# The edge mask of a graph attention layer: an indirect scatter into DRAM in place of one-hot matmuls

**Trace summary.** One profiled execution on the slowest core, in us unless ns is written; L12 is line 12 of the kernel. 1 busy time (PEld: TensorE's weight loads), 2 busy tenths in 40 slices (PEclk: granted clock), 3 DMA queues, 4 the chain that ended last, 5 costly groups with the idle time before them and its releaser, 6 DMA issues.

```text
span 848.5 us, 13190 instructions
## 1 busy us (share of the span) xinstructions
PE 817.7 (96%) x4140; PEld 700.7 (83%) x4141; DVE 622.6 (73%) x1089; ACT 442.4 (52%) x684; POOL 121.1 (14%) x154
## 2 busy tenths in 40 slices
PE   4999999999999997969999999999999999999998
PEld 3898878999999996849998878777777778877886
DVE  6872985876777773668544793999999996599467
ACT  4232422346566564151433673877887885587340
POOL 3010400000000013001610011021111121011133
PEclk9999999999999999989999999999999999999999
DMA  6434481332211113240974695899999999599237
GB/s 233 152 126 135 152 306 50 125 124 75 73 52 56 70 53 100 97 166 25 336 261 157 218 389 205 292 409 397 395 393 397 396 390 373 162 375 399 79 124 273
DMA packets 50295, 182.15 MB, mean 215 GB/s; under 512 B 6524, under 2 KB 6796, under 8 KB 50084
## 3 DMA queue, kind: packets, MB, share of 16 engines
q1 hardware_dynamic: 41364, 146.52, 47.3%
q0 software_dynamic: 8896, 35.17, 11.0%
HBM read 168.01 MB, written 19.42 MB: 221 GB/s over the span
## 4 chain that ended last, share of the span: by engine, by line
PE 86%; DVE 5%; ACT 2%; DMA 2%; issue 2%; POOL 1%; POOLq 0%; DVEq 0%; SPq 0%; ACTq 0%
PE bank L1092 27%; PE bank L1094 25%; PE bank L1093 25%; PE bank L1122 3%; PE bank L1267 2%; PE bank L1207 2%; PE bank L1099 1%; PE bank L1307 1%; DMA raw<-y_dram,row_i 1%; DVE ring L685 1%; DVE ring_tail L685 1%; DVE res L1078 1%; DMA res<-x 1%; ACT ring L625 1%; POOL raw L460 1%
## 5 line engine op out<-in xcount | busy, mean ns | idle before, releaser
L685 DVE TENSOR_TENSOR ring<-raw_more,ring 128x1024 fp32r<-128x1024 f32 x132 | 152.9, 1220 | 7.8 <-ACT ring L625 7.8
L1092 PE MATMUL bank<-ring,xgT 128*128 128x512 f32 x320 | 131.3, 410 | 0.0
L625 ACT ACTIVATE ring<-raw_more 128x1024 fp32r<-128x1024 f32 x124 | 124.7, 1060 | 5.4 <-PE bank L1094 5.0
L1094 PE MATMUL bank<-ring,xgT 128*128 128x512 f32 x320 | 126.6, 396 | 0.0
L1093 PE MATMUL bank<-ring,xgT 128*128 128x512 f32 x320 | 126.5, 395 | 0.0
L1092 PE MATMUL bank<-ring,ring_tail 128*128 128x384 f32 x352 | 120.8, 343 | 0.1
L1094 PE MATMUL bank<-ring,ring_tail 128*128 128x384 f32 x352 | 117.9, 335 | 0.0
L1093 PE MATMUL bank<-ring,ring_tail 128*128 128x384 f32 x352 | 117.6, 334 | 0.0
L685 DVE TENSOR_TENSOR ring<-raw,ring 128x1024 fp32r<-128x1024 f32 x80 | 94.5, 1220 | 5.6 <-ACT ring L473 4.2
L685 DVE TENSOR_TENSOR ring_tail<-raw,ring_tail 128x1024 fp32r<-128x1024 f32 x56 | 70.7, 1268 | 30.6 <-ACT ring_tail L473 30.5
L473 ACT ACTIVATE ring_tail<-raw 128x1024 fp32r<-128x1024 f32 x56 | 58.4, 1051 | 26.5 <-PE bank L1094 23.8
(11 more groups left out here) (219 smaller groups left out, 1451.0 us busy)
## 6 DMA issues: line engine op xcount, KB each, us to landing
raw<-weights SPq DMA_DIRECT2D x140, 512.0 KB, 4.9
raw_more<-weights SPq DMA_DIRECT2D x132, 512.0 KB, 5.8
y_dram<-y_sb POOLq DMA_DIRECT2D x20, 512.0 KB, 6.6
y_dram<-x POOLq DMA_DIRECT2D x11, 512.0 KB, 11.1
res<-x SPq DMA_DIRECT2D x3, 512.0 KB, 4.0
xn_dram<-rows POOLq DMA_DIRECT2D x3, 512.0 KB, 2.9
out<-res SPq DMA_DIRECT2D x6, 256.0 KB, 4.0
bo_b<-bo SPq DMA_DIRECT2D x1, 512.0 KB, 8.7
```

The lines of the kernel that those rows point to most:

```text
L625: a.activation(hi(dst + k), raw_of(r), ACT.Copy).then_inc(hi_done, 1)
L685: return v.tensor_tensor(dst, src, f32(high), ALU.subtract)
L1092: mm(ps, l_hi, r_hi, start=start, stop=False)
L1094: return mm(ps, l_lo, r_hi, start=False, stop=stop)
```

**Old kernel.**

| what | value |
|---|---|
| time, median of 3 runs | 850.02 us (849.91 to 851.33) |
| time of the profiled execution | 850.09 us |
| its span | 848.5 us |
| TensorE busy (PE) | 817.7 us, 96% |
| VectorE busy (DVE) | 622.6 us, 73% |
| ScalarE busy (ACT) | 442.4 us, 52% |
| GpSimd busy (POOL) | 121.1 us, 14% |
| DMA | 182.15 MB, mean 215 GB/s |
| chain that ended last | PE 86%, DVE 5%, ACT 2%, DMA 2% |

**Task.**

```python
def _build_mask(edge_index, edge_type, edge_type_weights, dtype):
    src, dst = (edge_index[0], edge_index[1])
    w = jax.nn.softplus(edge_type_weights)
    mask = jnp.full((N, N), -jnp.inf, dtype=dtype)
    mask = mask.at[src, dst].set(w[edge_type - 1])
    diag = jnp.diagonal(mask)
    idx = jnp.arange(N)
    mask = mask.at[idx, idx].set(jnp.where(jnp.isneginf(diag), w[3], diag))
    return mask
...
    q = x @ wq.T + bq
    k = x @ wk.T + bk
    v = x @ wv.T + bv
    q2 = (q @ wiq.T + biq).reshape(N, H, D).transpose(1, 0, 2)
    k2 = (k @ wik.T + bik).reshape(N, H, D).transpose(1, 0, 2)
    v2 = (v @ wiv.T + biv).reshape(N, H, D).transpose(1, 0, 2)
    scores = jnp.einsum('hnd,hmd->hnm', q2, k2) * scale + mask[None]
    attn = jax.nn.softmax(scores, axis=-1)
    out = jnp.einsum('hnm,hmd->hnd', attn, v2)
```

**Modification.** The mask is kept in DRAM as a table of 384*384 rows of one number. GpSimd fills the mask tile with ABSENT and the diagonal weight, stores it to the table, and then issues 48 indirect DMAs, one for each column of 128 edges, in 12 groups of 4; each group waits until all scatters before it have landed. Then it reads the table back into the mask tile. Edges that repeat later within the same group of 512 get an index out of bounds and are skipped, so the comparison in `repeats` is up to 512 wide instead of 128, and half of the groups move from the V projections to the second V product. The softplus of the type weights moves to the start, ahead of ScalarE's first projection. The additions of `bo` stay where they were in GpSimd's program, now behind the scatters and the issue of the read-back. The one-hots, their matmuls and the decoding are gone.

```diff
-MASK_CODES = ((0, 0), (2, 1), (3, 2), (4, 3))
+WEIGHT_OF_TYPE = (3, 0, 1, 2, 3)
+SKIP = float(1 << 18)
...
+        def pid_bank(group):
+            return bank[group if group < EG // 2 else 6 + group % 2]
...
+            put(g.memset(mask[:], ABSENT))
+
+
+            def after(ins):
+
+                put(ins)
+                pool.wait_ge(c_set, n_set[0])
+
+
+            pool.wait_ge(c_set, n_set[0])
+            pool.wait_ge(w8_done, 1)
+            put(g.tensor_scalar(own_w[:], ident[:], w8[:, 3:4], None, ALU.mult))
+            for t in range(T):
+                at = mask[:, t, t * P:(t + 1) * P]
+                after(g.tensor_scalar(at, ident[:], 0.0, ABSENT, ALU.is_equal, ALU.mult))
+                after(g.tensor_tensor(at, at, own_w[:], ALU.add))
+            pool.dma_start(mask_dram.rearrange("(t p n) a -> p t (n a)", t=T, p=P), mask[:]).then_inc(mask_filled, 16)
+
+            pool.wait_ge(ecol_done, 1)
+            for kind, n in enumerate(WEIGHT_OF_TYPE):
+                dst = of_type if kind else edge_w
+                after(g.tensor_scalar(dst[:], ecol[:, 2, :], float(kind), w8[:, n:n + 1], ALU.is_equal, ALU.mult))
+                if kind:
+                    after(g.tensor_tensor(edge_w[:], edge_w[:], of_type[:], ALU.add))
+
+            pool.wait_ge(mask_filled, 16)
+            for group in range(EG):
+                pool.wait_ge(edge_at_done, group + 1)
+                if group:
+                    pool.wait_ge(edges_in, 64 * group)
+                for c in range(4 * group, 4 * group + 4):
+                    pool.indirect_dma_start(mask_dram, bass.IndirectOffsetOnAxis(edge_at[:, c:c + 1], 0), edge_w[:, c:c + 1],
+                                            None, bounds_check=NODES * NODES - 1, oob_is_err=False).then_inc(edges_in, 16)
+            pool.wait_ge(edges_in, 64 * EG)
+            pool.dma_start(mask[:], mask_dram.rearrange("(t p n) a -> p t (n a)", t=T, p=P)).then_inc(mask_in, 16)
...
+            act.wait_ge(sp_ready, 1)
+            a.activation(w_in[:, 2, :], w_in[:, 1, :], ACT.Exp).then_inc(sp_exp, 1)
+            act.wait_ge(sp_exp, 1)
+            a.activation(w_in[:, 3, :], w_in[:, 2, :], ACT.Ln, bias=1.0).then_inc(sp_ln, 1)
...
-                if i == 2 * C + 4:
-
-                    act.wait_ge(sp_ready, 1)
-                    a.activation(w_in[:, 2, :], w_in[:, 1, :], ACT.Exp).then_inc(sp_exp, 1)
-                    act.wait_ge(sp_exp, 1)
-                    a.activation(w_in[:, 3, :], w_in[:, 2, :], ACT.Ln, bias=1.0).then_inc(sp_ln, 1)
-
-
-            act.wait_ge(mask_sum, 1)
+
+
...
             dve.wait_ge(edge_in, 32)
-            step(v.tensor_copy(ecol[:], ecol_i[:]))
+            v.tensor_copy(ecol[:], ecol_i[:]).then_inc(ecol_done, 1)
+            dve.wait_ge(ecol_done, 1)
             v.scalar_tensor_tensor(out=pid[:], in0=ecol[:, 0, :], scalar=float(NODES), in1=ecol[:, 1, :],
                                    op0=ALU.mult, op1=ALU.add)
 
-            step(v.tensor_scalar(val[:], ecol[:, 2, :], 0.0, 4.0, ALU.is_equal, ALU.mult))
-            step(v.tensor_tensor(val[:], val[:], ecol[:, 2, :], ALU.add))
-
-            step(v.tensor_scalar(pw[:], pw[:], 25, None, ALU.logical_shift_left))
-            step(v.tensor_tensor(val[:], val[:], pw[:].bitcast(F32), ALU.mult))
-
-            v.tensor_scalar(ident4[:, 0, :], ident[:], 1.0, None, ALU.mult)
-            v.tensor_scalar(ident4[:, 1, :], ident[:], 4.0 * 2.0 ** (28 - 127), None, ALU.mult)
             dve.wait_ge(gate_hi, 1)
             rest(gate_r[:, 1], gate_f[:], gate_r[:, 0]).then_inc(gate_lo, 1)
+            dve.wait_ge(small_in, 80)
+            step(v.tensor_scalar(w_in[:, 1, :], w_in[:, 0, :], -1.0, None, ALU.mult))
+            v.tensor_tensor(w_in[:, 1, :], w_in[:, 0, :], w_in[:, 1, :], ALU.min).then_inc(sp_ready, 1)
 
             def repeats(group):
 
...
                     dve.wait_ge(dup_done, group)
                 for i in range(4):
                     c = 4 * group + i
-                    ins = v.scalar_tensor_tensor(out=dup_junk[:, i, :], in0=bank[group % 6][:, P * i:P * i + P],
-                                                 scalar=pid[:, c:c + 1], in1=tri[:], op0=ALU.is_equal,
+                    later = 512 - P * i
+                    ins = v.scalar_tensor_tensor(out=dup_junk[:, i, 0:later], in0=pid_bank(group)[:, P * i:512],
+                                                 scalar=pid[:, c:c + 1], in1=tri4[:, 0:later], op0=ALU.is_equal,
                                                  op1=ALU.mult, accum_out=dup[:, c:c + 1])
                 ins.then_inc(dup_done, 1)
-
-            def onehots(s):
-
-                if s >= 2:
-                    dve.wait_ge(hot_used, s - 1)
-                for i in range(4):
-                    c = 4 * s + i
-                    v.tensor_scalar(onehot[:, s % 2, i, 0, :], iota16[:], ecol[:, 0, c:c + 1], None, ALU.is_equal)
-                    ins = v.tensor_scalar(onehot[:, s % 2, i, 1, :], iota16[:], ecol[:, 1, c:c + 1],
-                                          val[:, c:c + 1], ALU.is_equal, ALU.mult)
-                ins.then_inc(hot_done, 1)
-
-            def mask_codes():
-
-                dve.wait_ge(mask_sum, 1)
-                for t in range(T):
-                    top = bank[t][:, 0:NODES]
-                    v.tensor_scalar(mk_i[t], top.bitcast(I32), 22, 7, ALU.logical_shift_right, ALU.bitwise_and)
-                    v.tensor_scalar(mask[:, t, :], top, 0.0, ABSENT, ALU.is_equal, ALU.mult).then_inc(code_done, 1)
-
-            def mask_weights(t):
-                dve.wait_ge(code_done, t + 1)
-                for code, n in MASK_CODES:
-                    step(v.tensor_scalar(mk_t[t], mk_i[t], float(code), w8[:, n:n + 1], ALU.is_equal, ALU.mult))
-                    step(v.tensor_tensor(mask[:, t, :], mask[:, t, :], mk_t[t], ALU.add))
+                dve.wait_ge(dup_done, group + 1)
+                c = slice(4 * group, 4 * group + 4)
+                v.scalar_tensor_tensor(out=edge_at[:, c], in0=dup[:, c], scalar=SKIP, in1=pid[:, c], op0=ALU.mult,
+                                       op1=ALU.add).then_inc(edge_at_done, 1)
 
             for i in range(4 * C):
-                if 2 * C + 2 <= i < 2 * C + EG // 2 + 1:
-                    onehots(2 * (i - 2 * C) - 2)
-                    onehots(2 * (i - 2 * C) - 1)
                 if i < C:
                     proj_split(V0 + i, bank[6 + i % 2], vT[:, :, i, :], bias[:, 2, i:i + 1])
                 elif i >= 2 * C:
...
                     dst, b = (qT, 0) if n < K0 else (kT, 1)
                     proj_split(n, bank[6 + n % 2], dst[:, :, n % C, :], bias[:, b, n % C:n % C + 1])
                 split(i + RAWS)
+                if i == 0:
+                    dve.wait_ge(sp_ln, 1)
+                    step(v.scalar_tensor_tensor(out=w8[:], in0=w_in[:, 0, :], scalar=0.0, in1=w_in[:, 3, :],
+                                                op0=ALU.max, op1=ALU.add))
+                    v.tensor_scalar(w8[:], w8[:], 1.0 / SCALE, None, ALU.mult).then_inc(w8_done, 1)
                 if i < EG // 2:
-                    repeats(2 * i)
-                    repeats(2 * i + 1)
-                if i == EG // 2:
-                    dve.wait_ge(dup_done, EG)
-                    step(v.tensor_scalar(dup[:], dup[:], 0.0, None, ALU.is_equal))
-                    step(v.tensor_tensor(val[:], val[:], dup[:], ALU.mult))
-
-                    step(v.tensor_scalar(w_in[:, 1, :], w_in[:, 0, :], -1.0, None, ALU.mult))
-                    v.tensor_tensor(w_in[:, 1, :], w_in[:, 0, :], w_in[:, 1, :], ALU.min).then_inc(sp_ready, 1)
+                    repeats(i)
+                if C < i <= C + EG // 2:
+                    repeats(i - C + EG // 2 - 1)
                 if i == 2 * C - 1:
                     for b in range(6):
                         dve.wait_ge(v2_hi, b + 1)
                         at = v2[:, :, b // 2, 512 * (b % 2):512 * (b % 2) + 512]
                         rest(at[:, 1], bank[b][:], at[:, 0]).then_inc(v2_lo, 1)
-                if i in (2 * C - 2, 2 * C - 1):
-                    onehots(i - 2 * C + 2)
-                if i == 2 * C + EG // 2 + 1:
-                    dve.wait_ge(sp_ln, 1)
-                    step(v.scalar_tensor_tensor(out=w8[:], in0=w_in[:, 0, :], scalar=0.0, in1=w_in[:, 3, :],
-                                                op0=ALU.max, op1=ALU.add))
-                    step(v.tensor_scalar(w8[:], w8[:], 1.0 / SCALE, None, ALU.mult))
-                if i == 2 * C + EG // 2 + 2:
-                    mask_codes()
-                if i in (4 * C - 7, 4 * C - 5, 4 * C - 3):
-                    mask_weights((i - 4 * C + 7) // 2)
 
 
             dve.wait_ge(res_bo, T)
+            dve.wait_ge(mask_in, 16)
 
             def pair_split(n):
                 m = n - PAIR0
...
             def pid_rows(group):
 
-                if group >= 6:
-                    pe.wait_ge(dup_done, group - 5)
```

(56 more changed lines are left out.)

**Forecast.** TensorE was taken to bound the kernel where the change acts: 850 us less 24 us of matmuls plus about 3 us gives 829 us, range 824 to 842 us.

**Effect.** The kernel now needs 1.7% less time.

The changed kernel takes 835.87 us, median of 4 runs (834.64 to 836.43), against 850.4 us (849.91 to 851.33, 4 runs) for the kernel before: ratio 0.9827, 95% interval 0.9814 to 0.9841. That is 14.5 us or 1.7% saved, inside the range, but the kernel is 6.9 us slower than the 829 us that was called likeliest. The profiled execution has a span of 834.1 us.

The account below looks back on a forecast made before the run.

Parts of the forecast that it names:

- The price of the matmuls: Among TensorE's Q and K projections: six one-hot blocks at 3.8 to 3.9 us plus three diagonal matmuls, about 24 us saved.
- The chain of twelve scatter groups: Serial scatters on GpSimd during the projections: 9 us a group, 108 us for twelve, the last landing near 146 us.
- The feared 13 us a group: Scatter groups on GpSimd: slow four-byte writes among weight loads make attention wait about 40 us, 867 us total; slower had 0.07.
- The small costs: Early in the kernel: softplus moved ahead and duplicate tests four times as wide on VectorE may cost 1 to 3 us.
- The step that failed: Before attention: at 9 us a group the bo additions end about 154 us, before attention needs them near 163 us.
- The second half of that step: On GpSimd behind the scatters: three additions of bo, 2.42 us each, 7.3 us together, lasting until about 154 us.
- same: Whole kernel: the outcome that its time would count as unchanged, given a chance of 0.03.

**Why the prediction was right, and where 7 us went.**

The change saved 14.5 us (850.4 to 835.87 us) because 147 matmuls (144 of one-hots, 3 for the diagonal) left an in-order TensorE stream that is busy all the time, while the scatter that replaced them runs on GpSimd and the DMA engines and ends before its result is needed. The number that shows it: with the 147 matmuls put back beside the scatter, and the fills of the expert buffer in DRAM moved out of the way, the kernel took 852.91 us; without them, otherwise the same, 829.03 us. The difference is 23.9 us. Some 7 us of the gain were lost again, because the scatters pushed other work of GpSimd to the start of attention.

- **The price of the matmuls.** The prediction put six blocks at 3.8 to 3.9 us each and the rest at a little, 24 us in all, read from the distance between the start of a block and that of the next projection, not from the busy time of one matmul. From the first Q projection to the first score TensorE took 100.3 us with them, as in the kernel before, and 76.5 us without: 23.8 us. That the whole times differ by 23.9 us is partly luck, as a stretch of lower granted clock, some 1.5 us, stood in one of the two only.
- **The chain of twelve scatter groups.** The prediction said 9 us a group, start at 38 us, end near 146 us, additions of the bias until 154 us. The 9 us was a guess below the 11 us worked out from twelve scatters later in the kernel, with starts 1.69 us apart, 1.1 us for the last issue (that is the median of the twelve; the last took 0.96 us) and 4.9 us to land. The trace has 8.4 us a group, start at 40.9, read-back at 141.6, additions until 149.5 us. Starts within a group were mostly 1.28 us apart, and the wait for landing 3.2 us a group. The first scatter waited for GpSimd's own edge weights (0.9 us) and not, as predicted, for the filled mask. At 159.91 us ScalarE starts the attention evictions that wait for these additions; TensorE alone had held it up. The feared 13 us a group did not come: beside weight loads the writes to the table landed in 3.2 us at the median, store and read-back included.
- **The small costs.** Early stalls and wider duplicate tests were put at 1 to 3 us. With the matmuls back and the fills out of the way, all the rest of the change cost 1.9 us (852.91 against 851.0 us), with those 1.5 us of lower clock in it. The Q projections began 0.5 us late in the changed kernel, at 88.70 instead of 88.22 us, and 0.9 to 1.3 us late in the four kernels made from it by moving the fills or the additions or by putting the matmuls back.
- **The step that failed** is the claim that the end of the additions settles when attention starts: "So 9 us a group just fits." It left out what stands behind them on GpSimd. In the kernel before, eleven fills of 512 KB (of the expert buffer) were issued at 99 us, where TensorE waited for no weight load although the slowest of that stretch took 20.0 us. They follow the chain, so they moved to 149 us, close before the first softmax. There ScalarE and VectorE split two further weight pieces in program order ahead of the softmax, though TensorE does not need them yet. One load landed after 19.4 us, and the softmax started at 174.1 us instead of the 167.4 us of a run with the fills issued after the fourth head of attention. The profile before had a sign of the fills: the prediction called the DMA engines less than half busy along the chain, but from 106 to 127 us, behind the fills, their share was 0.91.
- **The second half of that step** is that the three bias additions now run back to back on GpSimd. One VectorE subtraction with both inputs in SBUF took 5.97 us beside them, against 1.22 us elsewhere in that stretch, and freed its buffer too late for the next load to go ahead of the fills. In the kernel before, where the additions came singly, such a subtraction took 2.08 us beside the first and 2.86 us beside the last. A VectorE instruction with one input in PSUM ran in its usual 0.62 us beside the first of the three. The Trainium skill, page "SBUF — State Buffer", section "Who interferes with whom", says that a VectorE instruction with two SBUF inputs contends with a GpSimd one that reads SBUF, and that the order of issue decides who blocks. The trace agrees on the contention, with the 5.97 and 0.62 us. On the order it goes further: the subtraction started at 144.65 us, during the first addition, and ended at 150.6 us, 1.1 us behind the third, so it was held across two further additions and not to the end of one.
- **Both are needed.** With the fills moved alone the kernel took 829.03 us, with the additions moved into the waits between groups and the fills at about the same time (148.2 us) 829.5 us, with both moved 828.42 us. Either one brings back 6 to 7 us, and the second adds nothing that can be measured. The theory that the fills did it alone fell with the second of these runs. In it the first of the two late pieces was issued ahead of the fills and landed in 3.8 us; the second came 0.59 us late. How much of that second piece's gain is owed to the fills starting 1.3 us earlier there was not tried apart.
- **How the 6.7 us arise.** Two late weight pieces (3.62 and 6.23 us of ScalarE's waiting) delay the first softmax by 6.7 us. After them TensorE's granted clock is 0.50 to 0.69 in three of the windows of 5 us from 165 to 185 us, and it was 1.00 throughout that stretch in the run with the fills alone moved; by its matmul starts, 0.32 us apart instead of 0.17 between 179.92 and 186.61 us, that adds some 3 us, an estimate worked out as 21 matmuls times 0.15 us. The last softmax is then 9.0 us later (305.8 against 296.8 us). Part is made up later, since the two spans differ by 6.7 us (834.1 and 827.4 us). How much of the end the clock alone is worth was not tried apart. A lower clock does not need a late piece: it is 0.77 and 0.89 in two windows from 165 to 175 us with both edits, where no piece is late, after the same 1.3 us of idling as in the run at 1.00.
- **The range and the chances.** The time fell inside the range of 824 to 842 us, but the 7 us above the likeliest time came from nothing that the prediction named: the chain came in time, the early stalls were small, and the loss came from the work behind the chain. That it stayed inside is in part luck. The chances were set too sharply as well: if less than 2% counts as the same, the 1.7% saved does, and "same" was given 0.03 although the part of the range above 833 us lies there.

**What to carry to other kernels.**

Price work in a saturated in-order stream by the distance between starts around it, not by the duration of one instruction. When a long chain is put on another engine, look beyond its last result: whatever stands behind it in that engine's program moves too, and bulk transfers that were harmless at one time can meet loads with little slack at another. Waits for landing in such a chain can be free room for short work of the same engine: three additions of 2.4 us fitted in and left the read-back at 142.1 us.

**What was not expected of the hardware.**

- An indirect DMA of up to 128 four-byte writes took GpSimd 0.97 us at the median and 1.28 us from one to the next. Four of them and their landing took 7.3 to 9.5 us.
- GpSimd's additions took their usual 2.4 us each, while the VectorE subtraction that started beside them took 5.66 to 6.23 us in the three kernels that kept them back to back. The cost was all VectorE's.
- A 512 KB weight load takes 3.3 us at the median between 80 and 200 us in the changed kernel, and up to 19.4 us beside eleven fills of the same size, issued within 5.4 us on another queue. Beside the same fills in the kernel before, loads took 12.6 to 20.0 us.
